# Batch 0's row neighbours as matmuls, VectorE in place of GpSimd for mask blending and weight splits

### What is the reference?

```python
x = x + zX*lap_features(x) + zY*lap_tokens(x) + zR*x*(1 - x)   # reflected at the edges
s = tanh(x @ W1 + b1) @ v                                      # A = 64 hidden, one score per token
x = x + (softmax(mask(type) + s) @ x) / count                  # mask: prefix, postfix or all but self
h = gelu(x @ fc1_w.T + fc1_b)                                  # 1024 hidden
x = x + concat(h @ fc2_w.T + fc2_b, h @ experts_w[id].T + experts_b[id])
x = x + (1-sg)*sum_e p[e]*((silu(x@Wg[e])*(x@Wu[e]))@Wd[e]) + sg*shared_expert(x)
```

### What does the change do?

- Batch 0's feature neighbours: no shifted loads (`rows_load(0, 0)`, `rows_load(0, 1)`) and no sums of them. TensorE multiplies x by four 128 x 128 matrices `beside` of 0, 1 and 2 (`neighbours`, 4 float32 matmuls of 512 columns for each half, into PSUM banks 2 to 5), and `stencil_near` on VectorE adds zX times the bank pair to poly. GpSimd builds the matrices ahead of its other constants with 8 selects and a memset. Batch 0 is cut at token 512 here.
- Masks are blended by VectorE (`masks`, three operations of 200 columns per batch), for batch 0 before the first masked scores, for batch 1 at (0, 5).
- The FC weights' low parts are made by VectorE (`fc_low`), in 10 pieces of 512 columns, placed between its other work.
- GpSimd's four sums for batch 1 start when batch 0's pooled x is there (`x2_summed`), beside the first FC steps.
- `fc_weights(0, 2)` stands before the score layers on ScalarE; the table probe waits for GpSimd's later memsets.
- `scaled_weights` is divided: the outer weights, the first half, the rows' split, the second half. `gates` moves to (1, 3).
- Warm-ups: 11 at the start (from `ident` on, before x), 3, then 8 ahead of `outer_transposed(0)` and 8 behind `pooled(0, 1)`.

```diff
-    WARM = [22, 3]
+    WARM = [11, 3, 8, 8]
...
+        LOW = TB
+        LOWS = [0, 2, 1, 3, 4, 6, 5, 7, 8, 9]
...
             x_load(0, 0)
-            rows_load(0, 0)
             x_load(0, 1)
-            rows_load(0, 1)
...
-            sp.wait_ge(fc_split, FCW // FCP)
+            sp.wait_ge(fc_split, FCW // LOW)
...
             nc.gpsimd.memset(ident[:, :], 0.0).then_inc(pool_step, 1)
+            nc.gpsimd.memset(beside[:, :, :], 0.0).then_inc(pool_step, 1)
+            pool.wait_ge(pool_step, 2)
...
+            fill_where(ident[:, :], ALU.not_equal, 1.0, [[-1, P]], 1).then_inc(beside_done, 1)
+
+            for c in range(DC):
+                fill_where(beside[:, 2 * c, :], ALU.not_equal, 1.0, [[-1, P]], 1, 1).then_inc(pool_step, 1)
+                pool.wait_ge(pool_step, 3 + 2 * c)
+                fill_where(beside[:, 2 * c, :], ALU.not_equal, 1.0, [[-1, P]], 1, -1).then_inc(pool_step, 1)
+                pool.wait_ge(pool_step, 4 + 2 * c)
+                fill_where(beside[:, 2 * c, :], ALU.not_equal, 2.0, [[P, P]], 1, (-1, -(P - 2) - P * (P - 1))[c]) \
+                  .then_inc(beside_done, 1)
+                fill_where(beside[:, 2 * c + 1, :], ALU.not_equal, 1.0, [[P, P]], 1, (-P * (P - 1), -(P - 1))[c]) \
+                  .then_inc(beside_done, 1)
...
-            rows_sum(0, 0)
-            pool.wait_ge(consts_done, 1)
-            chosen_masks(0)
-            rows_sum(0, 1)
...
-            blended_masks(0)
-            chosen_masks(1)
-            blended_masks(1)
-            for i in range(FCW // FCP):
-
-                if i == FCW // FCP - 1:
-                    for h in range(NTB):
-                        rows_sum(1, h)
-                    for h in range(NTB):
-                        tokens_sum(1, h)
-                pool.wait_ge(fc_hi_split, i + 1)
-                at = i * FCP
-                nc.gpsimd.tensor_tensor(fcw_lo[:, at:at + FCP], raw[:, at:at + FCP],
-                                        fcw_hi[:, at:at + FCP].bitcast(f32), ALU.subtract).then_inc(fc_split, 1)
+            pool.wait_ge(x2_summed, NTB * DC)
+            for h in range(NTB):
+                rows_sum(1, h)
+                tokens_sum(1, h)
...
-            act.wait_ge(pool_step, 2)
+            act.wait_ge(pool_step, 11)
...
+            act.wait_ge(fc1_in, 16)
+            fc_weights(0, 2)
             act.wait_ge(w1_in, 48)
             score_layer(0, 0)
             score_layer(0, 1)
-            act.wait_ge(fc1_in, 16)
-            fc_weights(0, 2)
...
+            def stencil_near(h):
+
+                dve.wait_ge(near_ps, h + 1)
+                part = poly[:, 0, :, h * TB:(h + 1) * TB]
+                link(nc.vector.scalar_tensor_tensor(part, ps[:, NEAR_BANK + DC * h:NEAR_BANK + DC * (h + 1), :],
+                                                    sc_in[:, ZX:ZX + 1], part, ALU.mult, ALU.add))
+
+            def masks(b):
+                if b == 0:
+                    dve.wait_ge(types_done, 1)
+                    dve.wait_ge(consts_done, 1)
+                link(nc.vector.tensor_scalar(blend[:, b, :], blend_src[:, 0, :], sel[:, 0, b:b + 1], None, ALU.mult))
+                for i in (1, 2):
+                    link(nc.vector.scalar_tensor_tensor(blend[:, b, :], blend_src[:, i, :], sel[:, i, b:b + 1],
+                                                        blend[:, b, :], ALU.mult, ALU.add))
+
+            def fc_low(first, last):
+
+                for i in LOWS[first:last]:
+                    dve.wait_ge(fc_hi_split, i // 2 + 1)
+                    nc.vector.tensor_tensor(fcw_lo[:, i * LOW:(i + 1) * LOW], raw[:, i * LOW:(i + 1) * LOW],
+                                            fcw_hi[:, i * LOW:(i + 1) * LOW].bitcast(f32),
+                                            ALU.subtract).then_inc(fc_split, 1)
...
-            stencil_rows(0, 0)
+            stencil_near(0)
             stencil_last(0, 0)
             stencil_square(0, 1)
-            stencil_rows(0, 1)
+            stencil_near(1)
             stencil_last(0, 1)
-            dve.wait_ge(masks_done, 1)
-            for h in range(NTB):
-                masked_scores(0, h)
-                maxima(0, h)
+            masks(0)
+            masked_scores(0, 0)
+            maxima(0, 0)
+            fc_low(0, 2)
+            masked_scores(0, 1)
+            maxima(0, 1)
...
-            scaled_weights(0)
+            outer_scaling(0)
+            own_scaling(0, 0)
             outer_rows_split(0)
+            own_scaling(0, 1)
             ctx_low(0)
             outer_spread(0, 0)
             outer_spread(0, 1)
-            gates()
+            fc_low(2, 4)
             pooled_added(0)
             x2_low(0)
             pooled_added(1)
             x2_low(1)
+            fc_low(4, 6)
+
+            between = {(0, 0): [lambda: stencil_square(1, 0), lambda: fc_low(6, 8)],
...
+                       (0, 5): [lambda: stencil_last(1, 1), lambda: masks(1)],
+                       (0, 6): [lambda: fc_low(8, 9)],
+                       (0, 7): [lambda: fc_low(9, 10)],
...
+            def neighbours(h):
+
+                pe.wait_ge(x_in[0][h], 16)
+                for c in range(DC):
+                    bank = ps[:, NEAR_BANK + DC * h + c, :]
+                    for i, d in enumerate((c, 1 - c)):
+                        last = mm(bank, beside[:, 2 * c + i, :], xT[:, d, h * TB:(h + 1) * TB], i == 0, i == DC - 1)
+                last.then_inc(near_ps, 1)
+
+            pe.wait_ge(beside_done, 1)
             keep_warm(WARM[0])
+            pe.wait_ge(beside_done, 1 + 2 * DC)
+            neighbours(0)
+            neighbours(1)
...
             outer_sums(0)
+            keep_warm(WARM[2])
             outer_transposed(0)
             weights_transposed(0, 0)
             weights_transposed(0, 1)
             pooled(0, 0)
             pooled(0, 1)
+            keep_warm(WARM[3])
```

More of the change, by code:

```diff
@@ L102, in stencil_attention_experts @@
         ident = early("ident", [P, P])
+        beside = early("beside", [P, 2 * DC, P])
         ones = early("ones", [P, P])
@@ L163, in stencil_attention_experts @@
         BANK_A, BANK_E, BANK_B = 4, 5, 6
+        NEAR_BANK = 2
         TOK_BANK = [[2, 4], [6, 6]]
@@ L166, in stencil_attention_experts @@
         SUMS = slice(KC, KC + KC * KC)
+        beside_done = sem("beside_done")
         consts_done = sem("consts_done")
+        types_done = sem("types_done")
+        near_ps = sem("near_ps")
         scal_in = sem("scal_in")
@@ L340, in _, with fill_where @@
             nc.gpsimd.memset(ident[:, :], 0.0).then_inc(pool_step, 1)
+            nc.gpsimd.memset(beside[:, :, :], 0.0).then_inc(pool_step, 1)
+            pool.wait_ge(pool_step, 2)
+            def fill_where(tile, compare, fill, pattern, row, base=0):
+                return nc.gpsimd.affine_select(out=tile, in_=tile, compare_op=compare, fill=fill, base=base,
+                                               pattern=pattern, channel_multiplier=row)
+            fill_where(ident[:, :], ALU.not_equal, 1.0, [[-1, P]], 1).then_inc(beside_done, 1)
[8 more added lines that the diff above has]
+                  .then_inc(beside_done, 1)
             nc.gpsimd.memset(ones[:, :], 1.0).then_inc(pool_step, 1)
@@ L350, in _ @@
             counts = [blend_src[:, i, P + KC * KC:NB] for i in range(3)]
[L352 to L357, removed]
             fill_where(masks[0], ALU.is_ge, NEG, [[-1, P]], 1)
@@ L392, in tokens_sum @@
                                         ALU.add).then_inc(tokens_summed, 1)
-            pool_steps = [9]
+            pool_steps = [14]
             def link(ins):
@@ L449, in stencil_poly @@
             def stencil_poly(b, h):
-                s0, s1 = CUTS[h]
+                s0, s1 = (h * TB, (h + 1) * TB) if b == 0 else CUTS[h]
                 act.wait_ge(x_in[b][h], 16)
@@ L688, in _, with cut @@
             nc.vector.tensor_scalar(neg_zr[:, :], sc_in[:, ZR:ZR + B], -1.0, None, ALU.mult).then_inc(coef_done, 1)
+            def cut(b, h):
+                return (h * TB, (h + 1) * TB) if b == 0 else CUTS[h]
             def gates():
@@ L701, in stencil_square @@
             def stencil_square(b, h):
-                s0, s1 = CUTS[h]
+                s0, s1 = cut(b, h)
                 part = poly[:, b, :, s0:s1]
@@ L707, in stencil_tokens @@
             def stencil_tokens(b, h):
-                s0, s1 = CUTS[h]
+                s0, s1 = h * TB, (h + 1) * TB
                 xb = xT[:, :, b * S:(b + 1) * S]
@@ L804, in denominators, with own_scaling, outer_scaling @@
                 link(nc.vector.reciprocal(recip[:, b, :], denom[:, b, :]))
[L806 to L810, removed]
+            def own_scaling(b, h):
+                nc.vector.tensor_tensor(probs[:, b, half(h)], probs[:, b, half(h)],
+                                        wide(recip[:, b, half(h)], 2, [P, KC // NTB, P]), ALU.mult) \
+                  .then_inc(probs_scaled, 1)
+            def outer_scaling(b):
```

(19 more changed lines are left out.)

23 lines of the change are left out of this document (4 added, 19 removed).

### What does the profiler show before the change?

The page is one execution under the profiler, slowest core; times in us unless marked ns, Lnnn a source line. Parts: engine busy times, 40 slices in busy tenths (PEclk is TensorE's granted clock), DMA queues, the critical chain, the costliest instruction groups (busy, mean ns, idle before and its releaser), DMA issues.

```text
span 1255.1 us, 16086 instructions
## 1 busy us (share of the span) xinstructions
PE 1223.9 (98%) x5400; PEld 999.6 (80%) x5400; DVE 881.5 (70%) x1461; ACT 637.6 (51%) x1060; POOL 45.0 (4%) x48
## 2 busy tenths in 40 slices
PE   5699999999999999999999999999999999999998
PEld 4467778888888888888888888888888888888886
DVE  6955867677668757775777677768766875787555
ACT  2544755455445544544555465445544554554443
POOL 7500000000000000000000000000000000000000
PEclk8899999999999999999999999999999999999999
DMA  8110200010001100110011010101100100010000
GB/s 248 40 51 1 64 13 26 1 51 26 26 1 53 36 13 13 50 35 3 25 38 38 0 38 25 38 0 38 37 26 0 50 25 25 13 38 0 6 27 34
DMA packets 21629, 39.74 MB, mean 32 GB/s; under 512 B 7138, under 2 KB 9698, under 8 KB 21474
## 3 DMA queue, kind: packets, MB, share of 16 engines
q1 hardware_dynamic: 20720, 39.39, 10.2%
q10 hardware_dynamic: 882, 0.02, 0.0%
HBM read 37.31 MB, written 2.10 MB: 31 GB/s over the span
## 4 chain that ended last, share of the span: by engine, by line
PE 93%; DVE 4%; ACT 1%; DMA 1%; issue 1%; SPq 0%; DVEq 0%; ACTq 0%
PE ps L1079 93%; DMA xT<-in_x_rows 1%; DVE x_dn L808 0%; DVE w_lo L870 0%; DVE outer_t L838 0%; DVE gate L695 0%; DVE xT L734 0%; ACT stage L580 0%; DVE h_lo L970 0%; DVE poly L727 0%; DVE row_max L769 0%; DVE x_lo L853 0%; PE ps L1096 0%; ACT h_hi L584 0%; DVE hidden L1018 0%
## 5 line engine op out<-in xcount | busy, mean ns | idle before, releaser
L1079 PE MATMUL ps<-xc_hi,w_hi 128*128 128x512 f32 x1008 | 392.6, 389 | 1.0 <-DVE ps L999 0.8
L1079 PE MATMUL ps<-xc_hi,w_lo 128*128 128x512 f32 x1008 | 392.2, 389 | 0.0
L1079 PE MATMUL ps<-xc_lo,w_hi 128*128 128x512 f32 x1008 | 392.1, 389 | 0.0
L617 ACT ACTIVATE silu<-ps 128x512 f32<-128x512 f32 x144 | 86.1, 598 | 325.1 <-PE ps L1079 325.1
L1079 PE MATMUL ps<-h_hi,w_hi 128*128 128x512 f32 x576 | 224.4, 390 | 0.9 <-DVE h_lo L985 0.5
L1079 PE MATMUL ps<-h_hi,w_lo 128*128 128x512 f32 x576 | 224.1, 389 | 0.0
L1079 PE MATMUL ps<-h_lo,w_hi 128*128 128x512 f32 x576 | 224.1, 389 | 0.0
L1079 PEld LDWEIGHTS ps<-xc_hi,w_hi 128*128 128x128 f32 x1008 | 189.2, 188 | 42.2 <-DVE ps L999 1.2
L1079 PEld LDWEIGHTS ps<-xc_hi,w_lo 128*128 128x128 f32 x1008 | 189.2, 188 | 39.3
L1079 PEld LDWEIGHTS ps<-xc_lo,w_hi 128*128 128x128 f32 x1008 | 189.2, 188 | 39.0
L985 DVE TENSOR_TENSOR h_lo<-hidden,h_hi 128x512 fp32r<-128x512 f32 x144 | 99.7, 692 | 144.0 <-ACT h_hi L631 144.0
(11 more groups left out here) (137 smaller groups left out, 1051.6 us busy)
## 6 DMA issues: line engine op xcount, KB each, us to landing
piece<-in_moe_w SPq DMA_DIRECT2D x72, 384.0 KB, 3.1
out_x<-xT SPq DMA_DIRECT2D x8, 256.0 KB, 2.4
xT<-in_x_rows SPq DMA_DIRECT2D x2, 528.0 KB, 5.3
x_up<-in_x_rows SPq DMA_DIRECT2D x2, 520.0 KB, 6.9
x_dn<-in_x_rows SPq DMA_DIRECT2D x2, 520.0 KB, 9.6
raw<-in_fc_w SPq DMA_DIRECT2D x1, 1024.0 KB, 10.5
x_up<-in_x_rows SPq DMA_DIRECT2D x2, 504.0 KB, 9.2
x_dn<-in_x_rows SPq DMA_DIRECT2D x2, 504.0 KB, 11.1
```

What stands on the lines that cost most here:

```text
L617: nc.scalar.activation(silu1[:, :], ps[:, BANK_E, :], ACT.Silu).then_inc(silu1_done, 1)
L1079: return nc.tensor.matmul(out_ap, lhsT, rhs, start=first, stop=last, skip_group_check=seeded)
```

### How long did it take before?

| | us |
|---|---|
| median of 3 runs (1255.63 to 1258.04) | 1257.29 |
| the profiled execution's own time | 1256.92 |
| its span on the core | 1255.1 |
| PE busy | 1223.9 (98%) |
| DVE busy | 881.5 (70%) |
| ACT busy | 637.6 (51%) |
| POOL busy | 45.0 (4%) |

### What was predicted before the run?

TensorE's chain of waits (93% of the span) was the bound: FC start 13.1 us earlier, only 6.9 left at the second `down` after GpSimd's sums, less 0.8 for slow matmuls. 1256.9 - 6.1 = 1250.8 us, range 1241.5 to 1254.5.

### Faster or slower?

The kernel now needs 0.58% less time.

| | before | after |
|---|---|---|
| median of the runs, us | 1255.63 (5 runs) | 1248.77 (5 runs) |
| range, us | 1253.33 to 1258.04 | 1246.39 to 1249.06 |
| ratio, 95% interval | | 0.9942 [0.9926, 0.9958] |
| profiled execution, own time / span | 1256.92 / 1255.1 | 1246.95 / 1244.8 |

The account below looks back on a forecast made before the run.

Parts of the forecast that it names:

- stand before the first `down`: FC phase: TensorE waits 5.7 us for h_lo(0), which stands behind GpSimd's first five instructions.
- my row: Start: profile row of score_layer, two matmuls in 4 records, 1.93 us at the higher clock; neighbours put at 7.7 from it.
- my mean over 44 records: Warm-ups: 44 records took 6.67 us in the profile before; 8 warm-ups (16 records) put at 2.4 by that mean.
- slow rest: FC phase: matmuls still slow behind the second down after TensorE's stand, put at 0.8 us (between 0 and 1.6).
- my own lower bound of 1248: Total: low end of the forecast's bounds, 1248 to 1253 us, by turns lost or won and the clock.
- forecast, B and half of C: Total: the outcomes counted as faster, 0.87; forecast 0.58, Rival B 0.22, and half of Rival C's 0.12.
- Rival B: FC phase: GpSimd's sums hide, VectorE wins the port pair or starts ahead; 15.0 us earlier, 1241.9 us; chance 0.22.
- Rival C: Front brings less: some neighbours slow, or a warm-up at the lower clock; 1253 to 1256 us; chance 0.12.
- D: Start: the 11 warm-ups don't lift the clock, all neighbour matmuls run slow; slower, 1259.3 us; chance 0.05.

Follow-up runs that it names:

- experiment 3: The run low_first: changed kernel with the third pair of FC weight splits moved ahead of the pooling's additions; 1248.27 us.
- low_first: Changed kernel with the third pair of FC weight splits before the pooling's additions, not between x2_lo and the first h_lo; 1248.27 us, 0.9944 to the kernel before.
- warm_0_3_8_8: Changed kernel without the 11 warm-up matmuls ahead of the neighbour matmuls; 1249.50 us, ratio 0.9962 to the kernel before.
- experiments 4 and 6: Changed kernel with GpSimd's four sums started elsewhere (1241.44 to 1242.70 us), and variants with warm-up groups set to 0 (1247.11 to 1249.50 us; with sums moved, 1242.17 and 1242.18).
- sums_placed: Changed kernel with GpSimd's four batch 1 sums each started where VectorE reads PSUM, reduces or waits for TensorE; 1242.70 us, ratio 0.9896 to the kernel before.
- sums_placed2: As sums_placed, but row sum 0 starts after the outer weights are scaled instead of at the exponents; 1242.03 us, ratio 0.9899 to the kernel before.

### Why was the prediction right?

| step | forecast | measured |
|---|---|---|
| warm-ups end / neighbours take | 6.7 / 7.7 | 6.84 / 7.05 |
| first score layer, its length | 14.4, 1.93 | 13.82, 1.93 |
| second masked score | 22.1 | 21.55 |
| transpose of the outer weights read | 32.9 | 31.88 |
| pooling starts | 35.3 | 34.48 |
| FC starts | 42.3 | 40.77 |
| GpSimd's sums start | 42.4 | 41.46 |
| first h_lo done | 52.05 | 50.70 |
| stand before the first `down` | 5.7 | 5.70 |
| second `down`, gain there | 57.25, 6.9 | 55.50, 8.6 |
| time of the runs, less than before | 6.1 | 7.3 [5.3, 9.3] |

The mechanism and nearly every step held. The neighbours cost 0.44 a record, not the 0.48 of my row: sixteen took 7.05 and four 1.93, so a record more costs 0.43, and about 0.2 comes once per row of them. The warm-ups of 8 took 1.9 and 1.7 from their start to the next matmul, not 2.4 and 2.3, since my mean over 44 records held slow ones at its head (some 15, an estimate from 0.22 a record in the first warm-ups and 0.11 in these). The neighbours with their start give 0.6, the warm-ups 1.1 of the 1.5 at the FC start; VectorE's steps in front of the pooling took 0.2 back. The transposes of x took 1.97 for 3.53, because the clock did not fall under them (1.00 from 20 to 25; before, 0.70 from 30 to 35); I had left them as they were, hidden behind VectorE, and that was harmless. After the stand the first 9 of the 12 matmuls were slow and the last of `up(3)` ran fast, so no slow rest remained behind the second `down`; I had put 0.8 there.

That the stand came out to the digit is luck: the sums start 0.7 behind the FC start, not 0.1, the block is 0.4 shorter, and the three ups take 0.3 longer. The place of the total needs care too. The profiled execution, 1246.95, lies under my own lower bound of 1248, the median of 1248.77 just inside. At the second `down` I had 6.9 and the traces give 8.6, which my errors above explain; the 10.0 between the own times hold the drop of 1.6 that is not the change's, and the 7.3 of the runs has an interval that takes in both 6.1 and 8.6. Two small slips don't matter: the spacing of the earlier trace rows is 0.227, not 0.228, and forecast, B and half of C add up to 0.86, not 0.87.

Rival B, that the sums hide, was worth trying to make true, but not by VectorE's order (experiment 3). The Trainium skill (SBUF — State Buffer, section "SBUF: two separate sides") leaves open what happens when both queues are full. These traces show turns: from 41 to 53 us exactly one waiting instruction of VectorE runs after each of GpSimd's, then GpSimd's next. `low_first` shows it best, since there only the identity of VectorE's instructions changed. It is no strict law: in the kernel before GpSimd ran two in a row (L426 from 17.98 to 19.35, L409 from 19.32 to 19.92) while the square of VectorE that had come up at 19.03 waited (1.96 for 1.20). Rival C didn't occur, and D not even in `warm_0_3_8_8`.

I called 0.87 faster, and the interval of the ratio lies clear of 0.2%.

### What carries over to other kernels?

Where GpSimd has several sums of about 2 us queued, each instruction of VectorE with two inputs in SBUF let one of them by here, until GpSimd's queue was empty. A critical step of VectorE pays for as many sums as it has such instructions in front of it, and moving work to the idle-looking engine can then cost more than it saves. The remedy was to start the sums where VectorE reads PSUM, reduces or waits.

Read a phase's gain at its first later meeting point, not at its end: here 14.6 us were won in front and 6 of them lost 10 us later, to a semaphore that started another engine's work. Before shortening a queue ask what the other queue will do with the room. And before explaining 1 or 2 us, go through both traces from point to point: a drop of the clock that stood in one and not in the other was worth 1.3 to 1.6 us, as much as several of the effects sought in experiments 4 and 6.

### What did the runs show of the hardware?

- Turns are kept even for tiny instructions: in `sums_placed` a product of 8 columns (L823) took 2.35 us, 0.17 of work, behind one row sum.
- GpSimd pays too: its second row sum took 2.75 in the changed kernel and 2.35 where VectorE read PSUM (`sums_placed2`).
- A reduction is not held up, even with its input in SBUF: in `sums_placed2` one of 512 columns (L781, at 23.26) took its usual 0.68 in the middle of a token sum (22.94 to 24.85).
- Eight float32 matmuls of 512 columns in a row took 7.03 to 7.05 us at the higher clock in eight of the kernels here, 7.38 to 7.59 in three where their head was still slow, and 9.11 without any warm-up.
